# A four-layer tower on one core: column attention with a new order of its values loop, an inverse root moved from GpSimd to VectorE and ScalarE in its scores loop, and one turn in the ALiBi attention

## The chip, the cores and the metric

The kernel runs on one core of one Trainium2 chip. Its time is the device time of one execution in microseconds (us), less is better. Engines are named as in the profile: PE is TensorE (its weight loads are PEld), DVE is VectorE, ACT is ScalarE, POOL is GpSimd, SP is SyncE.

## What is computed

The reference is a tower: token embedding, column attention, mixture of experts, ALiBi attention, a second mixture, periodic attention, a routed MLP, a two-way Mamba block and gated towers. The change touches the embedding with the column attention, and one line of the ALiBi attention. Cut to these:

```python
h = W[x] + pe[None, :, :]                       # x: (128, 128) token numbers, W: (50257, 64)
# column attention: attends over the batch index s, t; sums over the position l
mu  = mean(m); var = mean((m - mu)**2)          # m = layernorm(h)
mn  = (m - mu) * rsqrt(var + EPS) * gamma + beta
q, k, v = (mn @ Wq), (mn @ Wk), (mn @ Wv)       # 8 heads of 32
g   = sigmoid(mn @ Wg + bg)
att = softmax(einsum('slhc,tlhc->sth', q, k) * scale)
o   = einsum('sth,tlhc->slhc', att, v) * g
h   = h + o @ Wo + bo
...
# ALiBi attention, per sequence and head
wei = softmax(q @ k.T * scale + bias);  h = h + (wei @ v) @ Wo + bo
```

## The kernel before

Every engine's program is written out by hand: a stage is a block of five programs, and semaphores alone order them between engines. Inside one engine the order is the order of the code. The 128 positions are worked on in 16 tiles of 8 positions (`WIDE`, `W`), four pairs each (`PAIRS`). `sweep_wide` calls an engine's `slot` for tile -1 to 16; the middle tiles are a loop that holds two slots. A stage begins with a barrier of all engines.

**Scores stage** (`column_scores`, tile names `As_`, lines 209 to 396). POOL gathers the embedding rows of a tile with eight indirect DMAs (L250) into a double buffer. DVE adds the positions, centres (`embed`), sums the squares (`variance`), and later multiplies by the inverse root (`scaled`, L283). ACT squares (L316), keeps the embedded rows (L317) and turns PE's result into the projections' input (`normed`, L322, L323). POOL makes the inverse root as a power of -0.5 (L256), in its program behind the gathers of the next tile. PE turns a tile (`turn`, L359), projects q and k in four steps through one PSUM ring (`project`, L370), which ACT and DVE empty half each (`empty`, L329 and L288), and adds up the scores of the tile before (`scores`, L381). In a slot for tile n, DVE does embed and variance of tile n+2 between its four empties, and `scaled` of tile n+2 after the last of them.

**Values stage** (`column_values`, tile names `Av_`, lines 440 to 607). In the slot of tile n PE attends (`attend`, L580, two calls of two halves each) tile n, makes the values (`values`, L556) and gates (`gates`, L568) of tile n+1 through one ring that ACT and DVE empty, and the output projection (`output`, L589) of tile n-1. DVE empties half of the values (L468), multiplies by the gates (`gate`, L477, four per tile) and adds the output to `hs` (L483). ACT empties the other half (L524) and does the sigmoids (L530). The gated result `ogT` has one buffer.

**ALiBi stage** (`alibi_attention`, tile names `C_`). A slot is one of the 64 pairs of sequences (16 tiles of four pairs, q = 0 to 3). PE fills the scores (L1334 to L1344), turns the exponentials (L1355) and multiplies them with v (L1367), spreads the inverse sums across partitions (`spread_out`, L1377, a matmul with the identity), and between these does a projection or the output of another tile (`extra`, L1399 to L1420). ACT copies PE's results out.

Of the kernel before, what the change touches and what calls it, by code (L numbers as in the profile page):

```python
# [17 lines left out]
P = 128  # L18
# [190 lines left out]
def column_scores(nc, S, A, hs, mnT, acc):  # L209

    ident = S["ident"]
    with ExitStack() as ctx:
# [11 lines left out]
        total, var, rstd = sb("total", [P, W]), sb("var", [P, W]), sb("rstd", [P, W])  # L224
# [7 lines left out]
        var_ready, rstd_ready, xn_ready, turned, xT_ready = map(sem, ("var_ready", "rstd_ready", "xn_ready", "turned", "xT_ready"))  # L232
        filled, emptied_a, emptied_d, scored = map(sem, ("filled", "emptied_a", "emptied_d", "scored"))

        with nc.Block() as block:
# [6 lines left out]

            @block.gpsimd
            def _(pool):
                for n in range(WIDE + 1):
                    if n < WIDE:
                        if n >= 2:
                            pool.wait_ge(embedded, n - 1)
                        for g in range(W):
                            nc.gpsimd.indirect_dma_start(  # L250
                                out=rows[:, n % 2, g, :], out_offset=None, in_=A["L0_tok_W"][:, :],
                                in_offset=bass.IndirectOffsetOnAxis(ap=S["A_ids"][:, n * W + g:n * W + g + 1].bitcast(U32), axis=0),
                            ).then_inc((gathered_even, gathered_odd)[n % 2], 16)
                    if n >= 1:
                        pool.wait_ge(var_ready, n)
                        nc.gpsimd.tensor_tensor(rstd[:, :], var[:, :], S["neg_half"][:, :], ALU.pow).then_inc(rstd_ready, 1)  # L256

            @block.vector
            def _(dve):
# [51 lines left out]
            @block.scalar  # L311
            def _(act):
                def square(n):
                    act.wait_ge(xc_ready, n + 1)
                    wait_reuse(act, summed, n)
                    nc.scalar.activation(sq[:, :, :], xc[:, :, :], ACT.Square).then_inc(sq_ready, 1)  # L316
                    nc.scalar.copy(hs[:, bass.ds(n * W, W), :], x[:, :, :]).then_inc(kept, 1)  # L317

                def normed(n, p):
                    act.wait_ge(turned, n + 1)  # L320
                    wait_reuse(act, filled, (n - 1) * 4)
                    nc.scalar.activation(xT[:, p, :, :], xT_ps[:, :, :], ACT.Identity, bias=S["A_beta"][:, :], scale=S["A_gamma"][:, :])  # L322
                    nc.scalar.activation(mnT[:, bass.ds(n * PAIRS, PAIRS), :], xT_ps[:, :, :], ACT.Identity,  # L323
                                         bias=S["A_beta"][:, :], scale=S["A_gamma"][:, :]).then_inc(xT_ready, 1)

                def empty(k, n, p):
                    act.wait_ge(filled, 4 * n + k + 1)
                    wait_reuse(act, scored, (n - 1) * 4)
                    nc.scalar.copy((qT, kT)[k // 2][:, p, k % 2, 0, :, :], ring_ps[:, 0, :, :]).then_inc(emptied_a, 1)  # L329

                def slot(_, n, p):
                    if isinstance(n, int) and n == -1:
                        square(0)
                    if inside(n):
# [105 lines left out]
def column_values(nc, S, hs, mnT, attT):  # L440

    ident = S["ident"]
    with ExitStack() as ctx:
# [18 lines left out]
        with nc.Block() as block:  # L462
            @block.vector
            def _(dve):
# [5 lines left out]
                def gate(u, n, p):  # L470
                    dve.wait_ge(g_done, 2 * n + u + 1)
                    for half in range(2):
                        dve.wait_ge(turned, 4 * n + 2 * u + half + 1)
                        if half == 0:
                            wait_reuse(dve, y_ready, n)
                        here = slice(half * 4, half * 4 + 4)
                        nc.vector.tensor_tensor(ogT[:, u, here, :], oT_ps[:, u, here, :],  # L477
                                                gT[:, p, u, 2 * half:2 * half + 2, :, :].rearrange("p q r s -> p (q r) s"), ALU.mult).then_inc(gated, 1)

                def output(n):  # L480
                    dve.wait_ge(y_ready, n + 1)
# [1 line left out]
                    nc.vector.tensor_tensor(x, x, y_ps[:, :, :], ALU.add).then_inc(y_used, 1)  # L483

                def slot(_, n, p):
                    if inside(n + 1):
                        empty(0, n + 1, 1 - p)
                    if inside(n - 1):
                        output(n - 1)
                    if inside(n + 1):  # L490
                        empty(1, n + 1, 1 - p)
                    if inside(n):
                        gate(0, n, p)
                        gate(1, n, p)

                sweep_wide(dve, slot, 1)

# [47 lines left out]
            def _(pe):  # L545
# [25 lines left out]
                def attend(u, n, p):  # L571
                    if u == 0:
                        pe.wait_ge(v_a, 2 * n + 2)
                        pe.wait_ge(v_d, 2 * n + 2)
                    for half in range(2):
                        wait_reuse(pe, gated, 4 * n + 2 * u + half - 3)
                        for g in range(half * 4, half * 4 + 4):
                            for j in range(4):
                                head = 4 * u + j
                                ins = nc.tensor.matmul(oT_ps[j * CH:(j + 1) * CH, u, g, :], v[:, p, g // 2, g % 2, head * CH:(head + 1) * CH],  # L580
                                                       attT[:, head, :], start=True, stop=True)
                        ins.then_inc(turned, 1)

                def output(n):
                    pe.wait_ge(gated, 4 * n + 4)
                    wait_reuse(pe, y_used, n)
                    for g in range(W):
                        for u in range(2):
                            ins = nc.tensor.matmul(y_ps[:, g, :], ogT[:, u, g, :], S["A_wo"][:, u, :], start=(u == 0), stop=(u == 1))  # L589
                    ins.then_inc(y_ready, 1)  # L590

                def slot(_, n, p):
                    if inside(n):
                        attend(0, n, p)
                    if inside(n + 1):
                        values(0, n + 1, 1 - p)
                        values(1, n + 1, 1 - p)
                    if inside(n - 1):
                        output(n - 1)
                    if inside(n + 1):  # L600
                        gates(0, n + 1, 1 - p)
                    if inside(n):
                        attend(1, n, p)
                    if inside(n + 1):
                        gates(1, n + 1, 1 - p)

                sweep_wide(pe, slot, 1)


# [30 lines left out]
W = 8  # L640
# [14 lines left out]
def inside(n):  # L655

    return not isinstance(n, int) or 0 <= n < WIDE
# [401 lines left out]
def alibi_attention(nc, S, A):  # L1059
# [4 lines left out]
    with ExitStack() as ctx:  # L1064
# [56 lines left out]
        with nc.Block() as block:  # L1121
# [203 lines left out]
            def _(pe):  # L1325
# [1586 lines left out]
```

## Time and profile before

| | before |
|---|---|
| median of 3 runs | 5227.87 us (5219.52 to 5228.6) |
| profiled execution | 5222.49 us, span 5220.8 us |
| mean granted TensorE clock | 0.899 of full speed |
| PE busy | 4350.3 us, 83% of the span |
| DVE, ACT, POOL busy | 3439.4, 2879.0, 2475.9 us |

How to read it: the busy shares are means over some ten stages with different limits, so they say little about one of them. The scores stage takes about 9 to 234 us of the span, the values stage 245 to 494, the ALiBi stage 986 to 1660. The chain that ended last, as the page follows it, covers only the last stages, so these three are read from the instructions in order of time. A matmul whose operands are 32-bit floats stands in the trace as two instructions, a turn (a transpose) as one.

### The profile page before, as it was taken

The page shows a single profiled execution, that of the slowest core. Times are in us where ns is not written, and L with a number is a line of the kernel's source. Part 1 is how long each engine was busy: PE and PEld are TensorE (multiplying, and loading weights), DVE is VectorE, ACT ScalarE, POOL GpSimd, SP SyncE. Part 2 cuts the span into 40 slices and gives each one's busy share as a digit, 9 for nine tenths or more (in the row PEclk, how much of TensorE's full clock was granted, in tenths as well). Part 3 has the DMA queues.
Part 4 walks back from the last instruction along what each step waited for, and adds up shares of the span by engine and source line. Part 5 has one row for each costly group of instructions (what it writes and reads, how often), then busy time and mean ns, then how long its engine had stood idle before and what let it go on. Part 6 is the DMA issues. An engine that isn't in the chain of part 4 may idle for free. (4 is left out here: it accounts for less than half of the span.)

```text
span 5220.8 us, 83491 instructions
## 1 busy us (share of the span) xinstructions
PE 4350.3 (83%) x27226; PEld 2114.1 (40%) x27226; DVE 3439.4 (66%) x4741; ACT 2879.0 (55%) x4602; POOL 2475.9 (47%) x2175
## 2 busy tenths in 40 slices
PE   6787888788887988997768888888888888888697
PEld 3466222355554222555543333333333333333232
DVE  3433666577776776555437888888888888887432
ACT  2322545466664444111437777777777777776354
POOL 7411000255554111000217888888888888888200
PEclk9898999899999999555878999999999999999799
DMA  3000100000000000000002333333333333333001
GB/s 75 13 1 4 26 0 0 5 2 2 2 2 1 1 0 0 0 0 0 0 17 98 130 131 132 133 131 130 130 130 130 130 130 130 131 133 134 0 0 32
DMA packets 78248, 292.64 MB, mean 56 GB/s; under 512 B 36529, under 2 KB 40956, under 8 KB 45180
## 3 DMA queue, kind: packets, MB, share of 16 engines
q1 hardware_dynamic: 73980, 286.05, 15.4%
q0 software_dynamic: 4096, 4.20, 0.4%
q8 instruction: 120, 1.97, 0.2%
q14 instruction: 52, 0.43, 0.0%
HBM read 283.92 MB, written 6.29 MB: 56 GB/s over the span
## 5 line engine op out<-in xcount | busy, mean ns | idle before, releaser
L2154 POOL TENSOR_TENSOR G_state<-G_state,G_c_wide 128x512 f32<-128x512 f32 x1024 | 1294.3, 1281 | 367.5 <-DVE G_state L2065 357.9
L2065 DVE TENSOR_TENSOR_SCAN G_state<-G_decay_ps,G_drive 128x512 f32<-128x512 f32 x1024 | 1201.1, 1208 | 141.0 <-ACT G_decay_ps L2243 140.8
L2394 PE MATMUL G_y_ps<-G_state,ident 128*128 128x512 f32 x2048 | 1086.5, 637 | 17.7 <-DVE G_mixed L2048 17.2
L2255 ACT COPY G_drive<-G_drive_ps 128x512 f32<-128x512 f32 x1024 | 597.3, 584 | 188.2 <-PE G_drive_ps L2384 106.0
L2394 PEld LDWEIGHTS G_y_ps<-G_state,ident 128*128 128x128 f32 x2048 | 342.7, 194 | 446.7 <-issue 323.4
L2384 PE MATMUL G_drive_ps<-G_diag,G_duT 32*128 32x256 f32 x4096 | 326.3, 437 | 175.8 <-ACT G_drive L2255 172.9
L2243 ACT ACTIVATE G_decay_ps<-G_dt,G_af 128x508 f32<-128x508 f32 x512 | 351.4, 686 | 87.7 <-DVE G_state L2065 84.9
L2243 ACT ACTIVATE G_decay_ps<-G_dt,G_ab 128x508 f32<-128x508 f32 x512 | 354.4, 692 | 72.0 <-DVE G_state L2065 72.0
L2384 PEld LDWEIGHTS G_drive_ps<-G_diag,G_duT 32*128 32x128 f32 x4096 | 202.8, 202 | 389.9 <-ACT G_drive L2255 372.7
L1216 POOL TENSOR_TENSOR C_e<-C_e 128x512 f32<-128x512 f32 x128 | 162.2, 1267 | 284.4 <-ACT C_e L1276 284.4
L859 DVE TENSOR_TENSOR L0m_hid<-L0m_hid,L0m_cw_ps 128x1024 f32<-128x1024 f32 x128 | 156.2, 1220 | 138.0 <-PE L0m_cw_ps L998 109.2
L1282 ACT COPY C_eT<-C_eT_ps 128x512 f32<-128x512 f32 x256 | 150.8, 589 | 152.6 <-PE C_eT_ps L1355 152.6
L1355 PE MATMUL C_eT_ps<-ident,C_e 128*128 128x128 f32 x1024 | 167.3, 286 | 74.0 <-ACT C_eT L1282 74.0
L939 ACT ACTIVATE L1m_hid<-L1m_hid_ps,L_ffn_b 128x1024 f32<-128x1024 f32 x128 | 142.5, 1114 | 156.1 <-PE L1m_hid_ps L976 156.0
L939 ACT ACTIVATE L0m_hid<-L0m_hid_ps,L_ffn_b 128x1024 f32<-128x1024 f32 x128 | 142.4, 1113 | 147.2 <-PE L0m_hid_ps L976 146.9
L859 DVE TENSOR_TENSOR L1m_hid<-L1m_hid,L1m_cw_ps 128x1024 f32<-128x1024 f32 x128 | 156.2, 1220 | 99.6 <-PE L1m_cw_ps L998 92.4
L2673 DVE TENSOR_TENSOR H_two<-H_two,H_w_pair 128x1024 f32<-128x1024 f32 x64 | 78.5, 1226 | 194.0 <-ACT H_two L2702 194.0
L1584 POOL TENSOR_TENSOR E_rstd<-E_var,neg_half 128x4 f32<-128x4 f32 x32 | 32.2, 1006 | 357.9 <-DVE E_var L157 357.9
L892 POOL TENSOR_TENSOR L0m_rstd<-L0m_var,neg_half 128x8 f32<-128x8 f32 x16 | 26.2, 1636 | 370.4 <-DVE L0m_var L783 370.4
L1146 DVE TENSOR_REDUCE C_top<-C_s_ps 128x8 f32<-128x1024 f32 x128 | 156.3, 1221 | 58.2 <-PE C_s_ps L1344 58.2
L1150 DVE TENSOR_TENSOR C_e<-C_s_ps,C_top 128x1024 f32<-128x1024 f32 x128 | 156.8, 1225 | 21.7 <-DVE C_top L1146 18.1
L1355 PEld LDWEIGHTS C_eT_ps<-ident,C_e 128*128 128x128 f32 x1024 | 107.5, 141 | 146.2 <-ACT C_eT L1282 100.7
(434 smaller groups left out, 8601.2 us busy)
## 6 DMA issues: line engine op xcount, KB each, us to landing
G_c_wide<-G_c_rows SPq DMA_DIRECT2D x256, 1024.0 KB, 4.7
h<-in_positions_dram SPq DMA_DIRECT2D x1, 4096.0 KB, 12.6
out_dram<-h SPq DMA_DIRECT2D x1, 4096.0 KB, 20.7
As_rows<-in_L_tok_W_dram,A_ids POOLq DMA_INDIRECT x128, 2.5
G_c_rows<-G_low SPq DMA_DIRECT2D x64, 32.0 KB, 4.5
L_ffn_w<-in_L_ffn_W_dram SPq DMA_DIRECT2D x6, 256.0 KB
C_alibi<-in_alibi_dram SPq DMA_DIRECT2D x1, 464.0 KB, 3.1
H_w<-in_L_ffn_W_dram SPq DMA_DIRECT2D x2, 128.0 KB
```

Of the source, the lines that this page charges most:

```text
L859: nc.vector.tensor_tensor(hid[:, e % 4, :, :], hid[:, e % 4, :, :], cw_ps[:, :, :], ALU.mult).then_inc(gated, 1)
L939: nc.scalar.activation(hid[:, e % 4, :, :], hid_ps[:, e % 2, :, :], ACT.Gelu, bias=b1[:, e:e + 1]).then_inc(hid_ready, 1)
L1146: nc.vector.tensor_reduce(top[:, r, :, :], s_ps[:, :, r, :, :], X, ALU.max).then_inc(top_ready, 1)
L1150: nc.vector.tensor_tensor(e[:, q % 2, r, :, :, :], s_ps[:, :, r, :, :], bc(top[:, r, :, :], T), ALU.subtract).then_inc(shifted, 1)
L1216: nc.gpsimd.tensor_tensor(e64[:, :, :, :], e[:, q % 2, r, :, :, 0:64], e[:, q % 2, r, :, :, 64:128], ALU.add).then_inc(e64_ready, 1)
L1355: ins = nc.tensor.transpose(eT_ps[:, j, :], e[:, q % 2, r, j, u, :], ident[:, :])
L2065: nc.vector.tensor_tensor_scan(state[:, slot % RING, :], decay_ps[:, slot % 2, :, :].rearrange("p g t -> p (g t)"), drive[:, slot // HALF ...
L2154: nc.gpsimd.tensor_tensor(here, here, c_wide[:, slot // QUAD % 2, slot % QUAD, :], ALU.mult).then_inc(weighted, 1)
L2243: nc.scalar.activation(decay_ps[:, slot % 2, :, 1:], dt[:, k * (1 + p), :].rearrange("p (g t) -> p g t", g=G)[:, :, 1:], ACT.Exp, scale=S[ ...
L2255: nc.scalar.copy(dst, src).then_inc(drive_copied, 1)
L2384: ins = nc.tensor.matmul(drive_ps[:, b, (g % 2) * HALF * BLK:(g % 2 + 1) * HALF * BLK], duT[rows, k, g, :], diag[rows, k, g, side * HALF:( ...
L2394: nc.tensor.matmul(y_ps[:, :], ident[:, :], state[:, slot % RING, :], start=(s == 0), stop=(s == NST - 1)).then_inc(summed, 1)
```

## The change

In the scores stage the power on POOL is gone. DVE makes the reciprocal of the variance right behind the variance, ACT takes its square root (`root`) behind `normed`, and POOL's program holds gathers alone. In the values stage `attend`, `gate` and `output` are cut into halves and PE and DVE do the pieces in another order, with two buffers for `ogT`. In the ALiBi stage `spread_out` uses a transpose instead of a matmul with the identity. The diff, cut to its core:

```diff
 # column_scores, gpsimd
-                for n in range(WIDE + 1):
-                    if n < WIDE:
-                        if n >= 2:
-                            pool.wait_ge(embedded, n - 1)
-                        for g in range(W):
-                            nc.gpsimd.indirect_dma_start(...)
-                    if n >= 1:
-                        pool.wait_ge(var_ready, n)
-                        nc.gpsimd.tensor_tensor(rstd[:, :], var[:, :], S["neg_half"][:, :], ALU.pow).then_inc(rstd_ready, 1)
+                for n in range(WIDE):
+                    if n >= 2:
+                        pool.wait_ge(embedded, n - 1)
+                    for g in range(W):
+                        nc.gpsimd.indirect_dma_start(...)
 # column_scores, vector: variance(n)
+                    dve.wait_ge(var_ready, n + 1)
+                    nc.vector.reciprocal(over[:, :], var[:, :]).then_inc(over_ready, 1)
 # column_scores, scalar
+                def root(n):
+                    act.wait_ge(over_ready, n + 1)
+                    nc.scalar.activation(rstd[:, :], over[:, :], ACT.Sqrt).then_inc(rstd_ready, 1)
...
                     if inside(n + 1):
                         normed(n + 1, 1 - p)
+                    if inside(n + 2):
+                        root(n + 2)
 # column_values
-        ogT = sb("ogT", [P, 2, W, P])
+        ogT = sb("ogT", [P, 2, 2, W, P])
 # column_values, vector: gate(u, half, n, p)
+                    if u == 0 and half == 0:
+                        wait_reuse(dve, y_ready, n - 1)
 # column_values, vector: slot
                     if inside(n + 1):
                         empty(0, n + 1, 1 - p)
+                        empty(1, n + 1, 1 - p)
+                    if inside(n):
+                        gate(0, 1, n, p)
...
 # alibi_attention, tensor: spread_out
-                            ins = nc.tensor.matmul(eT_ps[:, 2 * r + u, :], wide[:, r, u, :, :].rearrange("p j c -> p (j c)"),
-                                                   ident[:, :], start=True, stop=True)
+                            ins = nc.tensor.transpose(eT_ps[:, 2 * r + u, :], wide[:, r, u, :, :].rearrange("p j c -> p (j c)"), ident[:, :])
```

How the change moves instructions is seen best where they stand in an engine's program. First PE's program in the values stage, the slot of tile 14, which stands written out behind the loop and is the same as one in it: before, with `Av_y_ps` the output projection, `Av_oT_ps` the attention, and `Av_ring_ps` from `A_wv` the values, from `A_wg` the gates.

```order
L580 MATMUL Av_oT_ps<-A_attT,Av_v 32x128 x32
L556 MATMUL Av_ring_ps<-A_wv,Av_xs 128x256 x8
L589 MATMUL Av_y_ps<-A_wo,Av_ogT 128x64 x16
L568 MATMUL Av_ring_ps<-Av_xs,A_wg 128x512 x2
L580 MATMUL Av_oT_ps<-A_attT,Av_v 32x128 x32
L568 MATMUL Av_ring_ps<-Av_xs,A_wg 128x512 x2
```

After, the same slot (the last row runs on into the first half attend of tile 15):

```order
L588 MATMUL Av_oT_ps<-A_attT,Av_v 32x128 x16
L565 MATMUL Av_ring_ps<-A_wv,Av_xs 128x256 x4
L598 MATMUL Av_y_ps<-A_wo,Av_ogT 128x64 x8
L565 MATMUL Av_ring_ps<-A_wv,Av_xs 128x256 x4
L588 MATMUL Av_oT_ps<-A_attT,Av_v 32x128 x16
L577 MATMUL Av_ring_ps<-Av_xs,A_wg 128x512 x2
L598 MATMUL Av_y_ps<-A_wo,Av_ogT 128x64 x8
L577 MATMUL Av_ring_ps<-Av_xs,A_wg 128x512 x2
L588 MATMUL Av_oT_ps<-A_attT,Av_v 32x128 x48
```

No two steps through the ring stand next to each other any more: between the two values steps stands half an output, between values and gates half of an attend call, between the two gates the other half output.

Second, ACT's program at the start of the scores stage, before:

```order
L316 ACT_TABLE_LOAD
L316 ACTIVATE As_sq<-As_xc 128x512
L317 COPY A_hs<-As_x 128x512
L316 ACTIVATE As_sq<-As_xc 128x512
L317 COPY A_hs<-As_x 128x512
L322 ACTIVATE As_xT<-As_xT_ps,A_beta,A_gamma 128x512
L323 ACTIVATE A_mnT<-As_xT_ps,A_beta,A_gamma 128x512
L329 COPY As_qT<-As_ring_ps 128x512
```

and after, the roots of tiles 0 and 1 among them:

```order
L315 ACT_TABLE_LOAD
L315 ACTIVATE As_sq<-As_xc 128x512
L316 COPY A_hs<-As_x 128x512
L320 ACT_TABLE_LOAD
L320 ACTIVATE As_rstd<-As_over 128x8
L315 ACTIVATE As_sq<-As_xc 128x512
L316 COPY A_hs<-As_x 128x512
L325 ACTIVATE As_xT<-As_xT_ps,A_beta,A_gamma 128x512
L326 ACTIVATE A_mnT<-As_xT_ps,A_beta,A_gamma 128x512
L320 ACTIVATE As_rstd<-As_over 128x8
L332 COPY As_qT<-As_ring_ps 128x512
```

A table load stands ahead of the first root, and one more ahead of the exponential of the softmax behind this stage. The loop of the scores stage holds a root in each slot, between `normed` and the emptying of the first k step, and no table load. In the ALiBi stage the program lists the same rows in the same order before and after, with a transpose in the place of a matmul.

## Rows read from the trace of the kernel before

**Rows 1.** Windows view, values and ALiBi stage; PEclk is the granted TensorE clock.

```profile
245.00:494.00 249.00, 205.42 (x2944) 156.40 (x2944) 72.96 (x112) 60.47 (x97) 28.94 (x32) 0.92 0.00 1
986.00:1660.00 674.00, 562.50 (x7648) 352.45 (x7644) 474.99 (x597) 423.35 (x676) 365.15 (x413) 1.00 0.01 2
```

**Rows 2.** Groups by line, POOL in the scores stage: busy, mean ns, idle before.

```profile
L250 POOL DMA_INDIRECT As_rows<-in_L_tok_W_dram,A_ids x128 | 129.7, 1013 | 46.4 <-issue 46.4
```

**Rows 3.** The same view, DVE in the scores stage.

```profile
L283 DVE TENSOR_TENSOR As_xn<-As_xc,As_rstd 128x512 f32<-128x512 f32 x16 | 11.1, 692 | 42.4 <-POOL As_rstd L256 42.4
```

**Rows 4.** Timeline, POOL, 66 to 80 us: start, duration, instruction, [idle before].

```profile
66.70 1.67 POOL L256 TENSOR_TENSOR As_rstd<-As_var,neg_half 128x8 f32<-128x8 f32 x1
68.55 1.44 POOL L250 DMA_INDIRECT As_rows<-in_L_tok_W_dram,A_ids  x1 [0.18 <-issue]
...
78.82 1.68 POOL L256 TENSOR_TENSOR As_rstd<-As_var,neg_half 128x8 f32<-128x8 f32 x1
```

**Rows 5.** Timeline, PE, two slots of the scores stage behind the last gather.

```profile
212.17 1.13 PE L370 MATMUL As_ring_ps<-As_xT,A_wq 64*128 64x512 f32 x4
...
221.40 1.13 PE L370 MATMUL As_ring_ps<-As_xT,A_wq 64*128 64x512 f32 x4
```

**Rows 6.** Timeline, PE, first k step of a slot with embed.

```profile
195.05 1.13 PE L370 MATMUL As_ring_ps<-As_xT,A_wk 64*128 64x512 f32 x4 [0.86 <-ACT As_qT L329]
```

**Rows 7.** Timeline, first q step of slots 0, 1 and 13.

```profile
38.63 2.08 PE L370 MATMUL As_ring_ps<-As_xT,A_wq 64*128 64x512 f32 x4 [5.10 <-ACT A_mnT L323]
...
44.34 0.68 DVE L288 COPY As_qT<-As_ring_ps 128x512 f32<-128x512 f32 x1
...
56.81 0.69 DVE L288 COPY As_qT<-As_ring_ps 128x512 f32<-128x512 f32 x1 [0.22 <-PE As_ring_ps L370]
...
202.70 0.68 DVE L288 COPY As_qT<-As_ring_ps 128x512 f32<-128x512 f32 x1
```

**Rows 8.** Groups by line and timeline: small operations, and a table load.

```profile
L418 DVE RECIPROCAL Am_total<-Am_total 128x8 f32<-128x8 f32 x1 | 0.2, 203 | 0.0
L2608 ACT ACTIVATE H_w<-H_w 128x8 f32<-128x8 f32 x1 | 0.2, 209 | 18.4 <-DVE H_w L2586 18.4
251.44 1.28 ACT L530 ACT_TABLE_LOAD   x1
```

**Rows 9.** Timeline, PE, part of a slot of the values stage.

```profile
330.44 1.13 PE L556 MATMUL Av_ring_ps<-A_wv,Av_xs 64*128 64x256 f32 x8
332.56 1.13 PE L556 MATMUL Av_ring_ps<-A_wv,Av_xs 64*128 64x256 f32 x8 [0.98 <-DVE Av_v L468]
333.62 3.79 PE L589 MATMUL Av_y_ps<-A_wo,Av_ogT 128*128 128x64 f32 x32
339.00 1.13 PE L568 MATMUL Av_ring_ps<-Av_xs,A_wg 64*128 64x512 f32 x4 [1.59 <-DVE Av_v L468]
```

**Rows 10.** Timeline, PE, attends: first of slot 1, second of slot 3, first of slot 15.

```profile
267.69 1.96 PE L580 MATMUL Av_oT_ps<-A_attT,Av_v 128*32 128x128 f32 x64
...
309.54 3.52 PE L580 MATMUL Av_oT_ps<-A_attT,Av_v 128*32 128x128 f32 x64
...
479.31 1.95 PE L580 MATMUL Av_oT_ps<-A_attT,Av_v 128*32 128x128 f32 x64
```

**Rows 11.** Groups by line, DVE and ACT in the values stage.

```profile
L477 DVE TENSOR_TENSOR Av_ogT<-Av_oT_ps,Av_gT 128x512 f32<-128x512 f32 x64 | 42.4, 686 | 29.7 <-PE Av_oT_ps L580 26.2 <-ACT Av_gT L530 2.1 <-issue 1.2
L530 ACT ACTIVATE Av_gT<-Av_ring_ps,A_bg 128x512 f32<-128x512 f32 x64 | 40.5, 683 | 121.6 <-PE Av_ring_ps L568 121.6
```

**Rows 12.** Timeline, PE, ALiBi stage: a turn, two spreads' surroundings.

```profile
1347.02 0.65 PE L1355 MATMUL C_eT_ps<-ident,C_e 128*128 128x128 f32 x4 [0.42 <-ACT C_eT L1282]
...
1348.35 1.16 PE L1377 MATMUL C_eT_ps<-ident,C_wide 128*128 128x128 f32 x8 [0.32 <-ACT C_eT L1282]
1349.43 1.14 PE L1409 MATMUL C_ring_ps<-C_wv,C_xT 64*128 64x256 f32 x8
...
1370.50 1.13 PE L1399 MATMUL C_ring_ps<-C_xT,C_wq 64*128 64x512 f32 x4 [0.21 <-DVE h L1185]
```

More of the change, by code:

```diff
@@ L223, in column_scores @@
         x, xc, sq = sb("x", [P, W, D]), sb("xc", [P, W, D]), sb("sq", [P, W, D])
-        total, var, rstd = sb("total", [P, W]), sb("var", [P, W]), sb("rstd", [P, W])
+        total, var, over, rstd = sb("total", [P, W]), sb("var", [P, W]), sb("over", [P, W]), sb("rstd", [P, W])
         xn = sb("xn", [P, W, D])
@@ L231, in column_scores @@
         embedded, total_ready, xc_ready, sq_ready, summed, kept = map(sem, ("embedded", "total_ready", "xc_ready", "sq_ready", "summed", "kept"))
-        var_ready, rstd_ready, xn_ready, turned, xT_ready = map(sem, ("var_ready", "rstd_ready", "xn_ready", "turned", "xT_ready"))
+        var_ready, over_ready, rstd_ready, xn_ready, turned, xT_ready = map(
+            sem, ("var_ready", "over_ready", "rstd_ready", "xn_ready", "turned", "xT_ready"))
         filled, emptied_a, emptied_d, scored = map(sem, ("filled", "emptied_a", "emptied_d", "scored"))
@@ L244, in _ @@
             def _(pool):
-                for n in range(WIDE + 1):
-                    if n < WIDE:
-                        if n >= 2:
-                            pool.wait_ge(embedded, n - 1)
-                        for g in range(W):
[L250 to L253, printed above, removed]
-                    if n >= 1:
-                        pool.wait_ge(var_ready, n)
-                        nc.gpsimd.tensor_tensor(rstd[:, :], var[:, :], S["neg_half"][:, :], ALU.pow).then_inc(rstd_ready, 1)
+                for n in range(WIDE):
+                    if n >= 2:
+                        pool.wait_ge(embedded, n - 1)
+                    for g in range(W):
+                        nc.gpsimd.indirect_dma_start(
+                            out=rows[:, n % 2, g, :], out_offset=None, in_=A["L0_tok_W"][:, :],
+                            in_offset=bass.IndirectOffsetOnAxis(ap=S["A_ids"][:, n * W + g:n * W + g + 1].bitcast(U32), axis=0),
+                        ).then_inc((gathered_even, gathered_odd)[n % 2], 16)
             @block.vector
@@ L333, in slot @@
                         square(0)
+                        root(0)
                     if inside(n):
@@ L468, in empty, with gate @@
                     nc.vector.tensor_copy(v[:, p, 2 * i:2 * i + 2, 1, :], ring_ps[:, 1, :].rearrange("p (q c) -> p q c", q=2)).then_inc(v_d, 1)
[L470 to L478, printed above, removed]
+                def gate(u, half, n, p):
+                    if half == 0:
+                        dve.wait_ge(g_done, 2 * n + u + 1)
+                    dve.wait_ge(turned, 4 * n + 2 * u + half + 1)
+                    if u == 0 and half == 0:
+                        wait_reuse(dve, y_ready, n - 1)
+                    here = slice(half * 4, half * 4 + 4)
+                    nc.vector.tensor_tensor(ogT[:, p, u, here, :], oT_ps[:, u, here, :],
+                                            gT[:, p, u, 2 * half:2 * half + 2, :, :].rearrange("p q r s -> p (q r) s"), ALU.mult).then_inc(gated, 1)
                 def output(n):
@@ L485, in slot @@
                 def slot(_, n, p):
+                    if inside(n):
+                        gate(0, 0, n, p)
                     if inside(n + 1):
                         empty(0, n + 1, 1 - p)
+                        empty(1, n + 1, 1 - p)
+                    if inside(n):
+                        gate(0, 1, n, p)
                     if inside(n - 1):
                         output(n - 1)
-                    if inside(n + 1):
-                        empty(1, n + 1, 1 - p)
                     if inside(n):
-                        gate(0, n, p)
-                        gate(1, n, p)
+                        gate(1, 0, n, p)
+                        gate(1, 1, n, p)
                 sweep_wide(dve, slot, 1)
@@ L569, in gates, with attend @@
                     ins.then_inc(g_filled, 1)
-                def attend(u, n, p):
-                    if u == 0:
+                def attend(u, half, n, p):
+                    if u == 0 and half == 0:
                         pe.wait_ge(v_a, 2 * n + 2)
                         pe.wait_ge(v_d, 2 * n + 2)
[L575 to L587, printed above, removed]
+                    wait_reuse(pe, gated, 4 * n + 2 * u + half - 3)
+                    for g in range(half * 4, half * 4 + 4):
+                        for j in range(4):
+                            head = 4 * u + j
+                            ins = nc.tensor.matmul(oT_ps[j * CH:(j + 1) * CH, u, g, :], v[:, p, g // 2, g % 2, head * CH:(head + 1) * CH],
+                                                   attT[:, head, :], start=True, stop=True)
@@ L588, in output @@
+                    ins.then_inc(turned, 1)
+                def output(half, n, p):
+                    if half == 0:
+                        pe.wait_ge(gated, 4 * n + 4)
+                        wait_reuse(pe, y_used, n)
+                    for g in range(half * 4, half * 4 + 4):
                         for u in range(2):
-                            ins = nc.tensor.matmul(y_ps[:, g, :], ogT[:, u, g, :], S["A_wo"][:, u, :], start=(u == 0), stop=(u == 1))
-                    ins.then_inc(y_ready, 1)
+                            ins = nc.tensor.matmul(y_ps[:, g, :], ogT[:, p, u, g, :], S["A_wo"][:, u, :], start=(u == 0), stop=(u == 1))
+                    if half == 1:
+                        ins.then_inc(y_ready, 1)
@@ L592, in slot @@
                 def slot(_, n, p):
                     if inside(n):
-                        attend(0, n, p)
+                        attend(0, 0, n, p)
                     if inside(n + 1):
                         values(0, n + 1, 1 - p)
+                    if inside(n - 1):
+                        output(0, n - 1, 1 - p)
+                    if inside(n + 1):
                         values(1, n + 1, 1 - p)
-                    if inside(n - 1):
-                        output(n - 1)
+                    if inside(n):
+                        attend(0, 1, n, p)
@@ L600, in slot @@
                     if inside(n + 1):
                         gates(0, n + 1, 1 - p)
-                    if inside(n):
-                        attend(1, n, p)
+                    if inside(n - 1):
+                        output(1, n - 1, 1 - p)
                     if inside(n + 1):
                         gates(1, n + 1, 1 - p)
+                    if inside(n):
+                        attend(1, 0, n, p)
+                        attend(1, 1, n, p)
                 sweep_wide(pe, slot, 1)
```

## Prediction

> **What bounds the three stages now.** I read the windows by stage first, then the groups by line of each stage, then the timeline of one or two slots, and last the waits. The windows give each stage's own figures: PE is busy 205 of 249 us in the values stage at a granted clock of 0.92, and 563 of 674 us in the ALiBi stage at 1.00 [rows 1]. What the reader is to see in the rest is which engine ends each slot.
>
> In the scores stage it is POOL. Its 128 gathers take 1.013 us each in the mean [rows 2], and between two powers nothing but eight gathers stands: the power of 66.70 is followed by the next at 78.82, a period of 12.1 us with no long gap [rows 4]. DVE waits 42.4 us in all for the inverse roots [rows 3]. The power starts only when POOL is through with the next tile's gathers, although the variance is ready long before, so DVE's `scaled` comes late, and the first empty of the next slot, which stands behind it in DVE's program, comes late too. PE then waits for that empty.
>
> In the values stage it is PE's own order. The second values step starts 2.12 us after the first, the output 1.06 us after the second: 1.06 us are lost to the emptying of the ring. The gates start 5.38 us after an output that takes some 3.72 (its row's 3.79 less the last one's drain): 1.66 us are lost because DVE had to add the output before it emptied the ring [rows 9]. The 14 slots from 267.69 to 479.31 take 15.12 us each. Part of that is the clock: the attend of 309.54 took 3.52 us instead of 1.95, at the lower of the two clock levels (1.2 instead of 2.4 GHz), behind the long wait ahead of the gates [rows 10]. I find six such attends among the 14 slots, 6 x 1.57 = 9.4 us, or 0.67 a slot.
>
> In the ALiBi stage PE's program is again the chain: the next step starts 1.08 us after the spread, with no wait [rows 12].
>
> **The change, part by part.**
>
> *Scores, POOL.* 16 powers leave (1.67 us each, 0.18 of waiting, and a first gather of 1.44 instead of about 0.94). Eight gathers then take 9.8 to 10.0 us: 10.27 from 68.55 to 78.82, less the long first one [rows 4].
>
> *Scores, the rest.* Without POOL's period, the slot is PE's. A slot with no embed lasts 9.23 us [rows 5]. With an embed, PE's first k step waits 0.86 us for ACT's second q copy [rows 6], because ACT squares and keeps tile n+2 before it. This wait stays. That makes 10.09 us, hardly more than POOL's 10.0, so both ends of the pipe meet and the gathers keep their lead of a tile. The reciprocal costs DVE 0.20 and the root ACT about 0.21 a tile by operations on the same 128x8 [rows 8]; no square root is in this trace, so the end above is what a wider ACT operation would take, half a microsecond, and the end below is nothing. I take 0.21, the row with the same shape and engine. The cover is thin: the root stands ahead of ACT's first k copy, which PE needs for the second k step, and by my count that copy would be about 0.1 us early. Without the cover a slot loses up to 0.5. Behind the waiting root stand ACT's k copies; the reciprocal it waits for comes about a microsecond before.
>
> Sum: slot 0 is not held up by the root of tile 1: DVE's first copy moves from 44.34 to about 40.8, when the step of 38.63 ends (3.5 us). The twelve slots 1 to 12 take (202.70 - 56.81) / 12 = 12.16 us each [rows 7]; slot 0 and slot 1 begin at the low clock and stay as they are. 11 x (12.16 - 10.09) = 22.8. Together **26 us**. Ends: 17 (half a microsecond lost per slot, and the start not gained) and 30 (slots of 9.8).
>
> *Table loads.* Two are added, ahead of the first root and ahead of the softmax's exponential. A load takes 1.28 us and starts without waiting for its activation's data [rows 8]. The first fits before tile 0's reciprocal or delays it by half a microsecond, ahead of the embed of tile 1, which waits for its gathers anyway; the second falls into the time in which ACT waits for DVE's subtraction. I take nothing; without cover, 2.6 us. The Trainium skill speaks against this mix: its page "ScalarE: Activation LUTs", section "What ACT_TABLE_LOAD costs", puts a switch to another set at 1.28 us for the load and 1.38 for a drain, and would have two switches at 5.3 us, an estimate from its figures. The load agrees with the row, the drain does not show as a gap ahead of the load of 251.44, and by the page the sum would be 5 us less of a gain.
>
> *Values.* In the new order, each step through the ring has other matmuls behind it. The values' empty (a copy like the 1.06 lost now) is covered by half an output, about 1.86 us; the second one by half an attend call (0.94), nearly; the first sigmoids, two of 0.683 [rows 11], by the other half output (1.86). Four gates of 0.686 on DVE come out between [rows 11], the last about 0.8 us into the next slot, where the output that needs it starts 2 us in. The second `ogT` buffer lets gates run ahead of the output. So both waits vanish, and with them, I take it, the drops of the clock that followed the longer one. 15.12 - 1.06 - 1.66 - 0.67 = 11.73, plus 0.1 for one more change of kind in a slot (in the ALiBi rows eight instructions take 1.16 and four 0.65, so one is 0.13 and a group's fixed part 0.14 [rows 12]): 11.83. 14 x (15.12 - 11.83) = **46 us**. Ends: 37, if the clock drops as often as now; 48, with no cost for the cut. In a new long wait DVE would stand in gate(0, 1), with the output's sum and two gates queued behind it, and PE's next output and attends wait for those.
>
> *ALiBi.* Eight instructions of 1.16 us together become four, which take 0.65 like the turn of the same 128x128 shape: 0.51 us a spread, 64 spreads [rows 12]. In 12 of them (q = 0) the next step waits 0.21 us for DVE's sum into h [rows 12], whose time hangs on the start of the slot; these gain nothing. In the other 52 PE goes on without a wait into the projection, the last values and the next slot's fill, from which DVE's maxima and all else hang. 52 x 0.51 = **26.5 us**. Ends: 20, if some slots come to wait for ACT's copies of the ring, and 33 with all 64.
>
> **Sum.** 5222.5 (the profiled execution) - 26 - 46 - 26.5 = 5124 us. That execution lies 5.4 us under the median of the three runs and 3 us above the lowest, so the runs' scatter adds about 5 us either way. A measurement of this kernel can tell about 0.2% (10.4 us) from no change.
>
> **Rivals.**
> 1. *The square root needs its own table against the squares and copies, in each tile.* Then a slot has two more loads, 2 x 1.28, on ACT ahead of copies that PE waits for: 10.09 + 2.57 = 12.66, above today's 12.16, and the scores gain turns into a loss of 2 us: 5152. For it: such pairs of loads stand in other stages' loops. Against it: the program lists none in this loop. Chance 0.06.
> 2. *The shorter spread is hidden.* If ACT's copy of the share or DVE's maxima end the slot, nothing comes of 26.5 us: 5150. The 12 spreads with a wait for DVE speak for it, the 52 without against. Chance 0.07.
> 3. *The waits of the values stage move instead of going.* If an emptying or a gate is late in the new order by what is lost now, only some of the clock drops are gained: 5222.5 - 52.5 - 5 = 5165. Against it, each cover above is longer than what it covers, but one of them by nothing. Chance 0.07.
> 4. *The other side: the clock falls in the values stage.* If PE, with its short waits at other places, is granted the low level through the stage, a slot takes 3.52/1.95 = 1.8 times as long [rows 10], 21.3 us, and 14 slots 87 us more than now; with the other two gains 5257, slower. It decides from an average slot of 18.9 us on, that is with the low level granted three quarters of the time; now it is granted so seldom that the stage's mean is 0.92, and the ALiBi stage with shorter waits holds 1.00 [rows 1]. Chance 0.02.
> 5. *Two of the three gains missing* (about 5175): 0.04; *gains given back to within 0.2%*: 0.02.
>
> **Numbers.** The forecast has 0.72. Its own range, from the ends of the terms (74 to 111 us of gain), is 5112 to 5149. Taking in rivals 1 and 2 and the runs' scatter below, 5108 to 5153 holds some 0.82. Faster by over 0.2%: 0.72 + 0.06 + 0.07 + 0.07 + 0.04 = 0.96; within: 0.02; slower: 0.02.
>
> **What would show it.** Scores: no POOL row but gathers, 1.25 us apart; slots of about 10.1 us on PE; DVE's wait ahead of L283's successor near nothing. Wrong if PE or ACT rows wait for the root. Values: no waits over 0.2 us on PE and slots of 11.8; a granted clock of 1.00. Wrong if attends of 3.5 us stay. ALiBi: spread of four instructions, 0.65 us, and most slots shorter by 0.5; wrong if the wait ahead of the next fill grows by that.

## The result, and the profile after

The changed kernel takes 5192.24 us (median of four runs, 5186.53 to 5197.71) against 5225.98 for the kernel before, run beside it (5219.52 to 5228.60): ratio 0.9937, 95% interval 0.9920 to 0.9954. It is faster by 34 us, not by the 99 predicted, and lies outside the range. The profiled execution is the longest of the four: 5197.71 us, its span 5196.0.

The three stages that the change touches are read first, by the rows that answer to those of before. In the **scores stage**, these are groups by line (busy us, mean ns, idle before) and PE's timeline at the first k step of three slots.

```profile
L282 DVE TENSOR_TENSOR As_xn<-As_xc,As_rstd 128x512 f32<-128x512 f32 x16 | 11.0, 686 | 1.7 <-ACT As_rstd L320 0.9 <-issue 0.8
L320 ACT ACTIVATE As_rstd<-As_over 128x8 f32<-128x8 f32 x16 | 3.4, 210 | 0.0
```

```profile
149.99 1.13 PE L376 MATMUL As_ring_ps<-As_xT,A_wk 64*128 64x512 f32 x4 [0.82 <-ACT As_qT L332]
...
159.94 1.13 PE L376 MATMUL As_ring_ps<-As_xT,A_wk 64*128 64x512 f32 x4 [0.64 <-ACT As_qT L332]
...
170.06 1.13 PE L376 MATMUL As_ring_ps<-As_xT,A_wk 64*128 64x512 f32 x4 [0.82 <-ACT As_qT L332]
```

DVE's wait for the root is 0.9 us instead of 42.4 [rows 3], the slot 9.95 and 10.12 us instead of 12.16, with the same wait for ACT's q copy as before [rows 6]. In the **values stage** PE's timeline shows the step that opens a slot, twice, and the three half attends that stand together. The two windows run from the start of the stage's first attend to the end of its last, first before and then after.

```profile
300.77 1.13 PE L565 MATMUL Av_ring_ps<-A_wv,Av_xs 64*128 64x256 f32 x8
...
309.89 2.83 PE L588 MATMUL Av_oT_ps<-A_attT,Av_v 128*32 128x128 f32 x96
312.64 1.13 PE L565 MATMUL Av_ring_ps<-A_wv,Av_xs 64*128 64x256 f32 x8
```

```profile
257.10:486.90 229.80, 192.34 (x2890) 148.22 (x2888) 69.69 (x108) 56.75 (x92) 27.41 (x29) 0.95 0.00 1
229.30:414.70 185.40, 183.08 (x2890) 139.65 (x2888) 74.64 (x109) 56.76 (x92) 27.05 (x29) 1.00 0.00 1
```

The slot is 312.64 - 300.77 = 11.87 us, with no wait in it, where it took 15.12; behind the stage's first half attend (1.64 us) none runs at the lower level (three halves take 2.83 to 2.92, where two took up to 3.52 [rows 10]), and the granted clock is 1.00 instead of 0.95. In the **ALiBi stage** a spread is four instructions of 0.65 us together, where eight took 1.16 [rows 12]. From the first of the 64 spreads to the last it takes 631.2 us instead of 651.9, 21 us less (all spreads' instructions with first and last start, before and after).

```profile
1240.85 0.65 PE L1393 MATMUL C_eT_ps<-ident,C_wide 128*128 128x128 f32 x4 [0.40 <-ACT C_eT L1298]
```

```profile
L1377 PE MATMUL C_eT_ps<-ident,C_wide x512: 274/276/378, 1004.0 to 1655.9; 128*128 128x128 f32 x171
L1393 PE MATMUL C_eT_ps<-ident,C_wide x256: 272/273/329, 928.5 to 1559.7; 128*128 128x128 f32 x128
```

So the gain is there: the last turn of the periodic attention begins at 2340.6 instead of 2437.2, 97 us earlier. Two stages behind it, whose own code is unchanged, give 72 us back. These windows (length, then busy time of PE, PE's loads, DVE, ACT and POOL, PEclk, DMA) show the routed MLP, first before and then after, and the Mamba stage from its first turn to its last, before and after.

```profile
2437.20:2714.20 277.00, 179.63 (x695) 130.01 (x694) 125.38 (x313) 95.31 (x232) 59.27 (x97) 0.75 0.00 0
2714.20:4703.30 1989.10, 1740.63 (x7737) 763.77 (x7738) 1628.20 (x1572) 1483.03 (x2575) 1614.30 (x1294) 0.94 0.35 128
```

```profile
2340.60:2625.60 285.00, 191.29 (x696) 137.39 (x694) 125.33 (x313) 95.31 (x232) 59.25 (x97) 0.72 0.00 0
2625.60:4678.60 2053.00, 1791.92 (x7738) 776.05 (x7739) 1628.88 (x1572) 1481.45 (x2575) 1613.97 (x1294) 0.92 0.34 124
```

DVE, ACT and POOL do the same work in the same busy time; the stage is 64 us longer all the same, and the MLP 8. The waits of after name one that before does not have at all; the timeline of ACT shows where it stands, and the list of DMA queues what goes with it (q14: packets, MB, share).

```profile
ACT G_decay_ps L2258 <- issue: 48.5, 13, 3.8
```

```profile
2932.15 1.50 ACT L2207 COPY G_xp<-G_ring_ps 64x256 f32<-64x256 f32 x4
2937.32 0.69 ACT L2258 ACTIVATE G_decay_ps<-G_dt,G_af 128x508 f32<-128x508 f32 x1 [3.67 <-issue]
```

```profile
q14 instruction: 117, 0.96, 0.1%
```

Before, q14 has this row:

```profile
q14 instruction: 52, 0.43, 0.0%
```

The copies of `G_xp` are the last of ACT's loop body, the decay the first of the next turn of the loop. The Mamba loop runs over two tiles and 14 times, so it jumps back 13 times: 13 stalls of some 3.7 us, and 117 - 52 = 65 more packets of instructions, five for each jump. ACT waits for no engine there; that it waits for its instructions is the theory tested below.

ACT's code grew by eight instructions ahead of that loop: five before and two in the scores loop (roots, a table load), one table load at the softmax. ACT's trace counts 294 instructions from one jump back of the Mamba loop to the next, in both kernels.

### The profile page after: what moved, and what is told of

It is laid out like the page before. It is cut to its first block and busy times, and to the rows that moved or that the text cites. A ratio compares the mean times of both kernels' runs of the same rounds, so it can differ in the third digit from the quotient of the medians.

```text
span 5196.0 us, 82985 instructions
## 1 busy us (share of the span) xinstructions
PE 4365.5 (84%) x26970; PEld 2085.8 (40%) x26970; DVE 3446.9 (66%) x4757; ACT 2877.4 (55%) x4620; POOL 2442.6 (47%) x2159
## 5 line engine op out<-in xcount | busy, mean ns | idle before, releaser
L2409 PE MATMUL G_y_ps<-G_state,ident 128*128 128x512 f32 x2048 | 1117.0, 653 | 17.7 <-DVE G_mixed L2063 16.7
L2409 PEld LDWEIGHTS G_y_ps<-G_state,ident 128*128 128x128 f32 x2048 | 354.0, 200 | 479.9 <-issue 338.8
```

Of the source, the lines that this page charges most:

```text
L2409: nc.tensor.matmul(y_ps[:, :], ident[:, :], state[:, slot % RING, :], start=(s == 0), stop=(s == NST - 1)).then_inc(summed, 1)
```

## The experiments

**Theory:** the place of ACT's loop in its program decides. The Trainium skill, page "Runtime: NRT & Kernel Launch", section "Instruction fetch mechanics", says that most engines hold two blocks of 256 instructions, and that a jump to a block no longer held waits for its load. The runs below agree with it on ScalarE and VectorE, though not with the size of its blocks, as the packets show further down. A loop of 294 touches two blocks at most places and three at some. **Rivals:** PE's clock falls into another rhythm because the stage begins earlier; the square root's table in ACT.

To place the loop, a directive fills the program so that what follows lands a given number of instructions behind a multiple of 256 (two instructions later the loop begins):

```diff
-def sweep(eng, slot, slots):
+def sweep(eng, slot, slots, align=None):
...
+    if align is not None:
+        eng.addr_align(256, offset=align)
     with eng.Fori(2, TILES - 3, 2) as n:
...
-                sweep(act, slot, SLOTS)
+                sweep(act, slot, SLOTS, align=0)
```

**The changed kernel, loop at a block's start** (the diff above).

> The changed kernel; only the place of one piece of code is altered: ScalarE's loop in the Mamba stage (294 instructions by the built program) is made to begin at a multiple of 256 instructions, by filler ahead of it. Theory (the code's place): the 64 us lost in the Mamba stage come from ScalarE reloading its instructions at each of the 13 jumps back, because eight added instructions ahead of it pushed the loop over one more block border; then the 13 stalls of some 3.7 us go, the two-tile period falls from 133 to 137 us back to 129.7, the queue q14 falls from 117 packets to about 52, and the time is 5192 - 62 = 5130 us (5120 to 5140). Rival 1 (TensorE's clock: the Mamba stage is slower because PE falls into another rhythm of its clock when it begins 89 us earlier): nothing changes, 5192. Rival 2 (the square root's table in ScalarE): nothing changes, 5192.

Measured: 5125.71 us (5122.21 to 5131.36), ratio to before 0.9807 (0.9788 to 0.9827). The stalls are gone. Its first and last turn in the Mamba stage, and the two ACT rows of the same place; q14 has 52 packets.

```profile
L2317 PE MATMUL G_ring_ps<-ident,G_xn x64: 272/273/472, 2619.5 to 4612.1; 128*128 128x128 f32 x64
```

```profile
2927.07 1.51 ACT L2209 COPY G_xp<-G_ring_ps 64x256 f32<-64x256 f32 x4
2928.49 0.68 ACT L2260 ACTIVATE G_decay_ps<-G_dt,G_af 128x508 f32<-128x508 f32 x1
```

The stage takes 4612.1 - 2619.5 = 1992.6 us, and two tiles 129.7 again. The computation, the root and the early start are all in this kernel; both rivals fall.

**The kernel before, with eight small copies.**

```diff
+        pad = sb("pad", [1, 8])
...
+                for at in range(8):
+                    nc.scalar.copy(pad[:, at:at + 1], ident[0:1, at:at + 1])
                 act.wait_ge(setup, 2)
```

> The kernel before, with eight copies of one element added on ScalarE in the setup of the Mamba stage, where ScalarE waits 8.9 us for VectorE anyway; the loop then begins at the same place in ScalarE's program as in the changed kernel, and nothing else is altered. Theory (the code's place): the Mamba stage gains 13 stalls of some 3.7 us, q14 goes from 52 to about 117 packets, and the time is 5226 + 62 = 5288 us (5275 to 5295). Rival 1 (clock) and rival 2 (square root's table): the copies are hidden, 5226.

Measured: 5293.00 us (5282.82 to 5295.77), ratio 1.0126 (1.0103 to 1.0148). The stage takes 4772.2 - 2723.1 = 2049.1 us, by its first and last turn, and ACT's wait is there:

```profile
ACT G_decay_ps L2246 <- issue: 48.3, 13, 3.9
```

Eight instructions with nothing to do cost 70 us, with no square root in the kernel and with the stage not begun earlier. Of the 70, 60 are the Mamba stage. Most of the rest is the MLP, whose code lies ahead of the copies: it took 285.8 us at a clock of 0.71 although it began at the same time as before. Over all fourteen profiles it took either 276.5 to 277.0 us or, in this run, in the changed kernel and in the run with sixteen copies below, 284.8 to 285.8. The run at 218 below, which has the changed kernel's instructions in the same places, took 276.9. So the 8 us lost there are no part of the change's mechanism.

**The parts alone:** the values and spreads of the change without its scores, and the scores without the rest.

> The new order of the values and the transposes, with the powers on GpSimd as before: ScalarE's program keeps its length. Theory (the code's place): no loss in the Mamba stage, so 5226 - 45 - 24 = 5157 us (5147 to 5167), q14 about 52 packets, period 129.7. Rival 1 (clock, by an earlier start): most of the 64 us are lost here too, 5215. Rival 2 (table): 5157 too; it parts from the theory in the second run.

> Reciprocal and root in the scores alone, values and spread as before: ScalarE's program has eight instructions more, as in the changed kernel. Theory (the code's place): the scores gain 28 us and the Mamba stage loses 62, so 5226 - 28 + 62 = 5260 us, slower than before (5245 to 5270), with about 117 packets in q14. Rival 1 (clock): the loss depends on when the stage begins, so anything from 5198 to 5260. Rival 2 (table): 5260 too; it parts from the theory in the first two runs.

Measured: 5153.80 us (5151.53 to 5159.02), ratio 0.9865 (0.9845 to 0.9885), with 52 packets; and 5265.65 us (5256.16 to 5273.50), ratio 1.0080 (1.0055 to 1.0105), with 117 packets and 13 stalls. The scores' edit alone makes the kernel slower although its stage is 28 us shorter. Values alone bring 46 us: the first turn of the first mixture of experts begins at 472.7 instead of 519.0. The spreads bring 21: from the first to the last they take 630.5 us instead of 651.9. Some 4 us more come from the first mixture, whose code no run changes: from its first turn to the first PE instruction of the ALiBi stage it took 448.4 us before, 444.4 here and 446.2 with the scores alone.

**Where the border lies.** The changed kernel with the loop at 208 and 224 (`align=208`, `align=224`).

> The changed kernel with ScalarE's Mamba loop begun 208 instructions behind a multiple of 256. With its 294 instructions and the two ahead of it, it ends about 504 behind that multiple, so it still touches two blocks of 256. Theory (the loop stalls only where it touches three blocks): no stalls, 52 packets in q14, 5126 us as with the loop at a block's start (5116 to 5136). Rival 1 (it is the beginning at a block's start that heals, and any other place costs): 5190. Rival 2 (the filler, not the place): 5126 here and in the next run.

> The same with 224 in place of 208: the loop now ends about 520 behind the multiple of 256, eight instructions into a third block. Theory (three blocks): 13 stalls, about 117 packets in q14, 5126 + 64 = 5190 us (5180 to 5200). Rival 1 (any place but a block's start costs): 5190 here and in the run before. Rival 2 (the filler alone heals): 5126.

Measured: 5138.84 us (5136.74 to 5144.96), ratio 0.9820 (0.9790 to 0.9851), with 54 packets, no stall at the jumps, and one wait of 8.2 us where ACT runs through the filler, which puts the time above the 5116 to 5136 expected; and 5139.42 us (5136.98 to 5144.18), ratio 0.9824 (0.9793 to 0.9855). At 224 no expectation came true: there are 13 stalls and 117 packets, as the three blocks say, but the stalls take 26.3 us in all, 2.0 each, and cost the stage only 4620.3 - 2620.7 - 1992.6 = 7 us.

So "three blocks" decides that there are reloads, but not what they cost. Two more places and a shift by copies (`pad` of 16, in the changed kernel) followed:

> The changed kernel with ScalarE's Mamba loop begun 218 behind a multiple of 256: it ends some two instructions into a third block (at 224, where it ended some eight into it, 13 stalls of 2.0 us cost 7 us in the stage; in the changed kernel, whose place is not known to the instruction, 13 of 3.7 cost 64). Theory (two loads in a row: where the loop jumps back soon after it has entered the third block, the block behind that is still on its way, and the block jumped to is loaded after it): 13 stalls of 3.7 us, 117 packets in q14, 5139 (the run at 208, with as much filler) - 2 + 60 = 5197 us (5185 to 5205). Rival (the stall is one load, and what made it 3.7 us was something else): 13 stalls of 2.0, 5146.

> The same at 221, some five instructions into the third block. Theory (two loads in a row): between the runs at 218 and 224, stalls of 2.0 to 3.7 us; 5139 to 5197. Rival (one load): 2.0 us, 5146.

> The same at 240, some 24 instructions into the third block. Theory (two loads in a row): stalls of 2.0 us as at 224, about 117 packets, little loss in the stage: 5135 to 5142. Rival (each block entered costs, the further in the more): stalls over 3.7 us, 5190 or more.

> The changed kernel with sixteen copies of one element more on ScalarE in the setup of the Mamba stage, hidden in the 8.9 us in which it waits there; the loop ends between 17 and 24 instructions into the third block. Theory (two loads in a row): the 13 stalls shrink from 3.7 to about 2.0 us, q14 stays at 117, and the time falls by 57 to 5135 us (5128 to 5145), although work was added. Rival (three blocks cost 64 us wherever the border lies): 5192.

| loop ends in the third block | packets in q14 | 13 stalls, us | Mamba stage in the profile, us | time, us (ratio to before, interval) |
|---|---|---|---|---|
| not (align 0) | 52 | none | 1992.6 | 5125.71 (0.9807, 0.9788 to 0.9827) |
| not (208) | 54 | none | 2003.0 | 5138.84 (0.9820, 0.9790 to 0.9851) |
| after 2 instructions (218) | 117 | 47.3 | 2061.1 | 5192.19 (0.9936, 0.9919 to 0.9952) |
| after 5 (221) | 117 | 24.9 | 1996.3 | 5136.62 (0.9837, 0.9820 to 0.9853) |
| after 8 (224) | 117 | 26.3 | 1999.6 | 5139.42 (0.9824, 0.9793 to 0.9855) |
| after 24 (240) | 117 | 25.4 | 1996.3 | 5131.38 (0.9822, 0.9806 to 0.9839) |
| after 18 (16 copies) | 117 | 25.6 | 1998.6 | 5146.07 (0.9850, 0.9832 to 0.9868) |
| after 2 (the changed kernel) | 117 | 48.5 | 2053.0 | 5192.24 (0.9937, 0.9920 to 0.9954) |

Where the changed kernel's loop lies follows from ACT's own instructions, counted in the traces with the filler. There are 8757 in the changed kernel and as many in the run at 218; the runs at 221, 224, 240, at a block's start and at 208 have 3, 6, 22, 38 and 246 more. So at 218 the directive added nothing: that run is the changed kernel over again, not a new place, and both loops end two instructions behind the border. The loop of before, eight instructions earlier, ends six ahead of it. The expectation at 218 took it for a run with as much filler as at 208, and was wrong in that. The two profiles of this one place have 2053.0 and 2061.1 us in the stage (the second is the longest of its four executions, 5203.86), so the place costs 60 to 68 us.

Three instructions, from 218 to 221, make the difference between 3.7 and 2.0 us a stall, and between 60 to 68 and 4 us of the stage; adding sixteen instructions to the changed kernel makes it 46 us faster (its profile has the long MLP, 284.8 us, which may be why it lies just above what was expected). That the copies lengthen the one kernel's time and shorten the other's, with no filler in either, leaves the place as the cause.

That two loads in a row make the 3.7 us was argued from this table; the packets of q14 show it. These are their rows in two windows, each the stall at the first jump back: 2933.65 to 2937.32 in the changed kernel, 2924.44 to 2926.66 in the run at 221.

```profile
q14 instruction: 2, 0.02, 1.1%
```

```profile
q14 instruction: 1, 0.01, 0.9%
```

In the changed kernel the two start 1.2 us apart. It is so at all 13 jumps there, at 218, in the kernel before with eight copies and in the scores alone: two packets start inside each stall, 1.2 to 1.6 us apart, and none in the 4 us ahead of it. At 221, 224, 240 and with sixteen copies no stall has more than one; at 221 and 224 another starts before the stall begins. That the first of the two holds what lies behind the loop is inferred from the order and not seen.

The packets also say how much one load is. Each of these carries 8192 bytes, and inside the loop they start some 128 instructions apart: at 240 behind the 145th and the 276th instruction, with sixteen copies behind the 158th and the 282nd. That is half of the block of 256 instructions that the Trainium skill gives (page "Runtime: NRT & Kernel Launch", section "Instruction fetch mechanics"), and here the measurement decides. A loop that ends two instructions into a third block of 256 is also two into a fourth of 128, and at every place tried the loop reaches the one just when it reaches the other, so no run tells which border counts.

Why 1.7 us more of stall costs four to five us more a jump is seen in part: a stall of 2.0 us is nearly hidden, and PE's busy time in the stage is 1792 and 1805 us where the stalls are long (the changed kernel, and the loop at 218; granted clock 0.92 and 0.91) and 1741 to 1747 at a block's start, at 221 and at 224 (0.93 to 0.95). How much of the loss is clock stays open.

**Other engines:** TensorE's ALiBi loop at a block's start (`sweep_wide(pe, slot, PAIRS, align=0)`, with the same two lines there), and VectorE's Mamba loop at 240 (`sweep(dve, slot, SLOTS, align=240)`), each on top of the first run's kernel.

> As the first run, and TensorE's loop in the ALiBi stage (741 instructions) also begins at a multiple of 256. Before each of its five jumps back PE waits 1.7 us for nothing that the profile shows, 8.5 us in all. Theory (these are reloads too, of a loop over four blocks where three would do): they go, 5126 - 8 = 5118 us, and q8 falls from 114 packets. Rival (PE holds more instructions than ScalarE, or 741 are too many at any place): the five waits stay, 5126.

> As the first run, but VectorE's loop in the Mamba stage (281 instructions) begins 240 behind a multiple of 256 and so touches three blocks. Theory (what holds of ScalarE holds of VectorE): 13 stalls of some 3.7 us on VectorE, which is busy 1652 of the stage's 2086 us and whose scans everything hangs from, so 5126 + 60 = 5186 us (5170 to 5200); another queue than q14 takes some 65 packets more. Rival (only ScalarE stalls, as it has table loads in its loop, or VectorE's stall is hidden): 5126.

Measured: 5143.67 us (5139.43 to 5158.94), ratio 0.9836 (0.9801 to 0.9872), and 5147.72 us (5147.27 to 5150.48), ratio 0.9841 (0.9810 to 0.9871). The wait of the first, then that of the second:

```profile
PE C_s_ps L1354 <- issue: 22.0, 6, 13.9
```

```profile
DVE G_total L2010 <- issue: 53.1, 14, 4.3
```

On PE the one wait of 13.9 us, ahead of the loop's first turn, is put down to the filler (the first run has none there); the other five still make 8.1 us, and q8 has 115 packets instead of 114, so these are not reloads that this placing heals, as the rival had it; what they are stays open. By the same section of the Trainium skill's page "Runtime: NRT & Kernel Launch" PE holds 2048 instructions, more than this loop; the run does not speak against it. VectorE stalls as ScalarE does, 13 times some 4 us (the fourteenth wait is at the stage's start), through the same queue, q14, again with 117 packets; but the stage loses 4627.6 - 2614.3 - 1992.6 = 21 us, a third of what was expected. That the other part lies beside other engines' work is likely but was not read from the trace.

## Why the prediction was wrong

By its own steps:

- *Scores, 26 us.* Right: 28 us, from 519.0 to 491.0 with the scores alone. In the changed kernel the start gains 2.0 us instead of 3.5 (DVE's first copy is at 42.34), and twelve slots, not eleven, gain 2.1 each. The root takes 0.210 and the reciprocal 0.202 us, as taken; the thin cover held: PE has no wait for the copy behind the root.
- *Table loads, nothing.* Right on the path: the load ahead of the first root takes 1.28 us, without idle time ahead of it, and the scores' term came out whole. The drain that the Trainium skill adds ("ScalarE: Activation LUTs", section "What ACT_TABLE_LOAD costs") does not show as idle time ahead of this load either. But the loads are two of the eight instructions that moved the code.
- *Values, 46 us.* Right: 46 alone, with slots of 11.87 us for 11.83. Rival 3 and rival 4 did not come: from the first attend to the last the clock rose from 0.95 to 1.00.
- *ALiBi, 26.5 us.* 21, at the low end of the term's 20 to 33, with 0.65 us a spread, as taken. The wait for DVE's sum ahead of the q projection grew from 0.21 to some 0.71 us, so those slots gained nothing, as the prediction had it; but behind two such waits the projection then took 2.08 and 1.83 us instead of 1.13 (at 1282.05 and 1486.3), wholly or in part at the lower clock level, and these two slots became some 1.5 us longer than before. The rest of the shortfall was not traced. Rival 2 did not come.
- *The sum, 5222.5 - 26 - 46 - 26.5.* This step failed. It carries the three gains to the end and takes everything behind the stages as unchanged because its code is unchanged. The code's place had changed. The sum lacked a term of 64 us for the Mamba stage (60 to 68 by the two profiles of this place), and no rival named one. With the loop put at a block's start, the same change measured 5125.71 us, where 5124 was predicted; that this is so close is partly luck, for the ALiBi term was some 5 us too large, the scores' 2 too small, and the first mixture was some 4 us shorter in that run without any change to it.

Nothing in the waits of before warns of it: ACT has no such stall there. What would have warned is the count of instructions: eight more on ACT ahead of a loop of 294, under the rule that the Trainium skill states on the page "Runtime: NRT & Kernel Launch", section "Instruction fetch mechanics", which the prediction did not weigh. That rule tells the risk, not whether it comes true: where the loop lay against the border came out only with the runs that move it. The price too is told by the runs alone, from 4 to 68 us for the same three blocks.

## What to carry to other kernels

An edit that adds or removes instructions on an engine moves all later code of that engine; look for long loops behind it (here 281 and 294 instructions), and count such a term among the rivals. In the trace the sign is a wait on "issue" ahead of a loop's first instruction, once a jump back, together with more packets in an instruction queue; the wait alone is not enough, as PE's ALiBi loop shows. Place the long loop at a block's start, as the first run does: that version, at 5125.71 us, beats both kernels. One place helps one loop in one program: every later edit ahead of it on that engine moves it again, unless a directive holds it.

## What the runs showed of the hardware that was not expected

- A loop of 294 instructions on ScalarE reloads at every jump where it touches three blocks of 256 instructions (or four of 128, which the places tried do not tell apart) and not where it touches two: five packets of 8192 bytes a jump. The stall is 2.0 us with at most one packet in it, and 3.7 with two, where the loop ends two instructions behind the border. VectorE's loop of 281, put at 240, does the same, with stalls of some 4 us.
- Filler is not free: 8.2 us once on ScalarE for the 246 instructions of the run at 208, 13.9 in the run with filler on TensorE.
- The same routed MLP, begun at the same time, took 277.0 or 285.8 us, at a granted TensorE clock of 0.75 or 0.71. What decides between the two is not known.
